# ScalarE takes the feed-forward normalisation and two kT copies; VectorE rotates tile 1 before it

## The chip, the cores and the metric

The kernel runs on one core of one Trainium2 chip. The metric is the device time of one launch in microseconds (us). The core has five engines with their own instruction streams: TensorE (PE, matmuls and transposes into PSUM), VectorE (DVE), ScalarE (ACT), GpSimd (POOL) and SyncE (SP, which issues loads). Each stream runs in the order in which the program was written, and an instruction starts when the semaphores that it waits for have reached their counts.

## The reference, cut to what matters

Two cross-attention blocks and a quantised linear layer come first (the first half of the program, phase A). The second half (phase B) computes, for each of 4 sequences of 512 tokens and 256 channels, two layers of local attention with a gated feed-forward:

```python
h = shift_token(x)                    # half of the channels come from the token before
q, k, v = split(h @ wqkv)             # 8 heads of 64
q, k = rotary_xpos(l2norm(q) * qs, l2norm(k) * ksc)
x = x + local_attention(q, k, v) @ wo
h = shift_token(x)
h = (h - h.mean()) / sqrt(h.var() + 1e-5) * lg + lb
a, g = split(h @ w1 + b1)
x = x + (a * gelu(g)) @ w2 + b2
```

## The kernel before

Phase B is a chain of stages. Each stage but the last runs the attention of one item (a sequence in a layer) together with the feed-forward of the item before; loop_b emits seven such stages and an eighth with a feed-forward alone. A stage works on 4 tiles of 128 tokens (t = 0 to 3). The order of the work is a hand-written list, sequence_b (L174): each engine goes through the list and runs its own handler for each step, so the list is the order on every engine's queue. Steps ("a", ...) belong to the attention, ("f", ...) to the feed-forward.

At the head of a stage each tile t goes through these steps. PE computes q, k and v into PSUM (a_q on PE; q and k in banks 0 and 1 for even tiles, 3 and 4 for odd ones, v in bank 2). ACT squares q and k and copies v out (L1007, L1012). DVE sums the squares (sumsq, L1339), multiplies by the cosines (roped, L1344), applies the floor to the sums (sumsq_f, L1350) and multiplies by the sines (rotated, L1355). POOL takes the inverse root (rnorm, L813). DVE adds roped and rotated into qk (L1374, step "sum"), and POOL scales qk by rnorm (L825). PE turns qk (step "tt", L1552), ACT copies qT (L1020) and DVE copies kT (L1379). PE's a_q of tile t waits for the rotary of tile t-2 to free the banks (rope_done), and DVE's sum of tile t waits until PE has turned tile t-2 (kT_psum).

Between these lie the steps of the feed-forward's LayerNorm. DVE takes statistics (f_ln), PE shifts them by a token (f_sh on PE), DVE aggregates mean and variance (L1466, end of f_sh), POOL takes the inverse root frstd (L749, L751), DVE normalises r1 into hn in eight pieces of 128x128 (f_hn, L1473) with a 1x1 `first` among them (L1477), PE turns hn (f_ft), ACT rounds it to fT_hi (L869) and DVE subtracts for fT_lo (L1108). After the rotary of the four tiles come four softmax windows (scores, maximum, Exp, scaling by POOL at L831, transposes, values), with the feed-forward's gate, up and down products spread among them. POOL's f_res (L849, r2 = r1 + b2) stands between the rotary and the first window. The next stage starts from the down product and the last output projection.

Of the kernel before, what the change touches and what calls it, by code (L numbers as in the profile page):

```python
# [233 lines left out]
def build(nc, io, phases="ABC"):  # L234
    with ExitStack() as ctx:
# [3 lines left out]
        def signal(name, per):  # L239
            return Signal(ctx.enter_context(nc.semaphore(name)), per)  # L240
# [122 lines left out]
        first = at(123200, "first", [1, 1])  # L363
# [141 lines left out]
        first_done = signal("first_done", 1)  # L505
# [4 lines left out]
        f_rstd = signal("f_rstd", 1)  # L510
# [218 lines left out]
        def _(pool):  # L729
# [136 lines left out]
        def _(act):  # L866
# [237 lines left out]
        def _(dve):  # L1104
# [339 lines left out]
            if "B" in phases:  # L1444
# [618 lines left out]
```

## Time and profile before

| | |
|---|---|
| median of 3 runs | 1383.75 us (1377.93 to 1384.61) |
| profiled execution, its own time | 1372.22 us |
| its span, first to last instruction | 1370.4 us |
| busy share of PE, DVE, ACT, POOL | 81%, 63%, 44%, 33% |
| granted TensorE clock, mean | 0.883 |
| phase B in the span | from about 612 us |
| phase B: PE, DVE, ACT, POOL busy in those 758 us | 623, 474, 327, 336 us |

The seven stages take about 97 to 114 us each (612 to 709, ..., 1218 to 1316), the last one 54 us. Times of a stage are read from the span's start; the sixth, 1118 to 1218 us, is read closely below. A busy share over the whole span tells little here, because at the head of a stage the engines hand a tile from one to the next.

### The profile page before, as it was taken

What the parts mean: (1) busy time and instruction counts of PE and PEld (TensorE: products, weight loads), DVE (VectorE), ACT (ScalarE), POOL (GpSimd) and SP (SyncE); (2) the same over time, 40 slices, a digit from 0 to 9 for tenths busy, and PEclk for the clock granted to TensorE, in tenths of its full rate; (3) what the DMA queues carried; (4) which work ended last, traced back from release to release, by engine and by line L of the source; (5) the groups of instructions that cost most, each with busy time, mean ns of one, the idle gap of its engine ahead of it and who ended that gap; (6) DMA issues with size and microseconds to landing.
All of it is one profiled execution on the core that took longest, in us unless ns stands there. A gap on an engine that the chain in (4) does not pass through costs nothing.

```text
span 1370.4 us, 19139 instructions
## 1 busy us (share of the span) xinstructions
PE 1115.7 (81%) x6618; PEld 796.7 (58%) x6618; DVE 867.5 (63%) x2238; ACT 597.6 (44%) x1275; POOL 453.9 (33%) x347
## 2 busy tenths in 40 slices
PE   5558889889988789877878897897978887887867
PEld 4445445545444443566666685675776676675756
DVE  3646776776786675449538558568538548548643
ACT  3213455455464447523623634635533624624611
POOL 2320220320221211207416517426407517427512
PEclk8868899799796887969999999998979999999978
DMA  3032023113132100110000001000110100000000
GB/s 119 12 69 44 13 56 58 43 44 52 36 109 47 39 32 17 62 55 13 19 17 1 31 17 55 23 32 20 47 55 0 47 17 23 23 15 31 0 31 16
DMA packets 25950, 49.27 MB, mean 36 GB/s; under 512 B 6288, under 2 KB 17040, under 8 KB 25872
## 3 DMA queue, kind: packets, MB, share of 16 engines
q1 hardware_dynamic: 18960, 39.88, 11.2%
q10 hardware_dynamic: 6912, 8.39, 1.8%
q8 instruction: 44, 0.72, 0.2%
q14 instruction: 34, 0.28, 0.1%
HBM read 27.02 MB, written 8.39 MB: 26 GB/s over the span
## 4 chain that ended last, share of the span: by engine, by line
PE 54%; DVE 21%; ACT 9%; issue 7%; POOL 4%; SPq 1%; DMA 1%; ACTq 0%; DVEq 0%; POOLq 0%
PE bank L1538 11%; PE bank L1539 9%; PE bank L1540 9%; PE bank L1787 4%; PE bank L1552 4%; PE bank L1676 4%; PE bank L1709 4%; PE bank L1777 3%; DVE nmax L1278 3%; PE bank L1769 2%; ACT prob L1029 2%; DVE sumsq L1339 2%; POOL rnorm L813 1%; DVE roped L1344 1%; DVE rotated L1355 1%
## 5 line engine op out<-in xcount | busy, mean ns | idle before, releaser
L1278 DVE TENSOR_REDUCE nmax<-bank 128x1 f32<-128x512 f32 x256 | 167.9, 682 | 47.5 <-PE bank L1676 46.9
L977 ACT ACTIVATE p<-bank 128x512 f32<-128x512 f32 x256 | 146.1, 595 | 106.6 <-PE bank L1696 104.2
L813 POOL TENSOR_TENSOR rnorm<-sumsq_f,half_neg 128x16 f32<-128x16 f32 x32 | 92.9, 2902 | 276.9 <-DVE sumsq_f L1350 276.9
L831 POOL TENSOR_TENSOR prob<-prob,erec 128x512 f32<-128x512 f32 (+1 forms) x128 | 121.7, 953 | 165.7 <-DVE erec L1398 163.6
L1676 PE MATMUL bank<-kstack,qstack 48*128 48x512 f32 x256 | 125.4, 538 | 50.5 <-DVE nmax L1278 34.0
L1676 PEld LDWEIGHTS bank<-kstack,qstack 48*128 48x128 f32 x256 | 48.7, 206 | 139.9 <-DVE nmax L1278 87.0
L1696 PE MATMUL bank<-qstack,kstack 50*128 50x512 f32 x256 | 127.1, 540 | 0.6 <-ACT p L977 0.6
L1538 PE MATMUL bank<-wqkv_hi,hT_hi 128*128 128x512 f32 x192 | 88.6, 461 | 43.4 <-DVE hT_lo L1108 21.5
L749 POOL TENSOR_TENSOR vareps<-meanvar,ln_eps 128x4 f32<-128x4 f32 x16 | 3.2, 199 | 289.1 <-DVE meanvar L1117 289.1
L1538 PE MATMUL bank<-fT_hi,w_hi 128*128 128x512 f32 x192 | 86.2, 449 | 11.9 <-DVE gelu L1493 10.4
L1777 PE MATMUL bank<-identx,prob 128*128 128x128 f32 x448 | 65.2, 285 | 32.6 <-ACT probT L2004 18.8
L1539 PE MATMUL bank<-wqkv_lo,hT_hi 128*128 128x512 f32 x192 | 84.3, 439 | 0.0
L1540 PE MATMUL bank<-wqkv_hi,hT_lo 128*128 128x512 f32 x192 | 83.9, 437 | 0.0
L1709 PE MATMUL bank<-p,v 128*32 128x512 f32 x512 | 82.8, 724 | 0.0
L1777 PEld LDWEIGHTS bank<-identx,prob 128*128 128x128 f32 x448 | 48.9, 143 | 55.0 <-issue 34.3
L1539 PE MATMUL bank<-fT_lo,w_hi 128*128 128x512 f32 x192 | 80.0, 417 | 0.0
L1540 PE MATMUL bank<-fT_hi,w_lo 128*128 128x512 f32 x192 | 79.6, 415 | 0.0
L1029 ACT ACTIVATE prob<-roped,nmax 128x256 f32<-128x256 f32 (+1 forms) x128 | 60.2, 472 | 37.2 <-DVE nmax L1390 37.1
L854 POOL TENSOR_TENSOR hidT_lo<-gelu,hidT_hi 128x512 fp32r<-128x512 f32 x48 | 61.6, 1284 | 44.7 <-DVE hidT_hi L1496 44.7
L1769 PE MATMUL bank<-kT,qT 64*128 64x256 f32 (+1 forms) x512 | 67.4, 378 | 10.3 <-DVE rotated L1355 5.2
L1538 PEld LDWEIGHTS bank<-wqkv_hi,hT_hi 128*128 128x128 f32 x192 | 41.8, 218 | 57.7 <-DVE rotated L1355 21.8
L1029 ACT ACTIVATE prob<-rotated,nmax 128x256 f32<-128x256 f32 (+1 forms) x128 | 60.3, 473 | 29.9 <-DVE nmax L1390 28.1
(259 smaller groups left out, 2913.0 us busy)
## 6 DMA issues: line engine op xcount, KB each, us to landing
kstack<-kpT_hi SPq DMA_DIRECT2D x64, 64.0 KB, 2.3
qstack<-qpT_hi SPq DMA_DIRECT2D x64, 64.0 KB, 2.3
y_in<-stream SPq DMA_DIRECT2D x8, 512.0 KB, 4.8
r<-stream SPq DMA_DIRECT2D x8, 512.0 KB, 3.2
wqkv_raw<-in_wqkv SPq DMA_DIRECT2D x2, 1536.0 KB, 7.7
w_raw<-in_w SPq DMA_DIRECT2D x2, 1536.0 KB, 6.5
xb<-in_x ACTq DMA_DIRECT2D x4, 512.0 KB, 3.8
cb<-in_ctx ACTq DMA_DIRECT2D x4, 512.0 KB, 5.0
```

Source lines behind the costliest of these rows:

```text
L813: pool.tensor_tensor(rnorm[:], sumsq_f[:], half_neg[:], ALU.pow).then_inc(rnorm_done.sem, 1)
L831: pool.tensor_tensor(prob[:, c, :, lo:], prob[:, c, :, lo:], erec[:, n, :].unsqueeze(2).to_broadcast([P, 2, 2 * P - lo]), ALU.mult).then_i ...
L977: act.activation(p1[:, n % XRING, (k % XG) * SEQ:(k % XG + 1) * SEQ], bank[:, 5 + k % 2, :], ACT.Exp).then_inc(p1_done.sem, 1)
L1029: last = act.activation(prob[:, c, i, lo:], masked[c][:, i, lo:], ACT.Exp, bias=nmax[:, n, i:i + 1], scale=-1.0, accum_out=esum[:, n, i:i ...
L1278: dve.tensor_reduce(nmax1[:, qt, col:col + 1], bank[:, 3 + i % 2, :], X_AXIS, ALU.max, negate=True).then_inc(nmax1_done.sem, 1)
L1538: pe.matmul(out, lh, rh, start=start and k == 0, stop=False)
L1539: pe.matmul(out, lh, rl, start=False, stop=False)
L1540: last = pe.matmul(out, ll, rh, start=False, stop=stop and k == n - 1)
L1676: pe.matmul(bank[:, 3 + i % 2, :], qstack[rows, g, jj, tile_of(qt)], kstack[rows, g, jj, :], start=True, stop=True).then_inc(s1_psum.sem, 1)
L1696: pe.matmul(bank[:, 5 + k % 2, :], kstack[rows, g, jj, tile_of(kt)], qstack[rows, g, jj, :], start=True, stop=True).then_inc(s1T_psum.sem, 1)
L1709: last = pe.matmul(bank[32 * j:32 * j + XV, 2, :], v1[:, it % 2, kt, 8 * (j // 2) + 2 * g + j % 2, :], p1[:, (XH * it + n) % XRING, j * SE ...
L1777: last = pe.transpose(bank[:, first_bank + c % 2, tile_of(2 * i + k)], prob[:, c, i, tile_of(k)], ident)
```

## The change

In phase B alone:

- f_hn leaves DVE. ACT does it (the new f_hn): eight Identity activations of 128x128, hn = frstd * r1 + nmr, with per-partition scale and bias.
- For its bias, DVE's f_sh ends with one small instruction more (nmean = -mean, 128x8), and POOL's f_sh with one more (nmr = nmean * frstd, 128x8), which waits for both. PE's product that broadcasts the first column reads nmr instead of `first`, whose instruction goes.
- ACT copies kT of tiles 0 and 1 out of PSUM behind qT (tt_copies); DVE keeps those of tiles 2 and 3.
- In sequence_b the step ("a", "q", 1) stands ahead of ("f", "hn"). On DVE the rotary of tile 1 thus comes straight after the sum of tile 0, and on ACT the squares and v copy of tile 1 come ahead of the normalisation. The rest of the list is written out per engine, with PE's order as it was.

```diff
-    third = [("a", "q", 2), ("f", "ft")]
-    if engine in ("dve", "act"):
-        third.reverse()
-    fourth = [("a", "tt", 0), ("a", "sum", 2), ("a", "q", 3)]
+    seq = [("a", "yt"), ("f", "wo"), ("f", "ln"), ("a", "q", 0), ("f", "sh"), ("a", "sum", 0), ("a", "q", 1), ("f", "hn"), ("a", "sum", 1), ("wo",)]
     if engine == "pe":
-        fourth.reverse()
-    seq = [("a", "yt"), ("f", "wo"), ("f", "ln"), ("a", "q", 0), ("f", "sh"), ("a", "sum", 0), ("f", "hn"), ("a", "q", 1), ("a", "sum", 1), ("wo",), *third,
-           *fourth, ("f", "res"), ("a", "tt", 1), ("f", "gate", 0), ("f", "gate", 1), ("a", "sum", 3)]
+        seq += [("a", "q", 2), ("f", "ft"), ("a", "q", 3), ("a", "tt", 0)]
+    elif engine == "act":
+        seq += [("f", "ft"), ("a", "q", 2), ("a", "tt", 0), ("a", "q", 3)]
+    elif engine == "dve":
+        seq += [("f", "ft"), ("a", "q", 2), ("a", "tt", 0), ("a", "sum", 2), ("a", "q", 3)]
...
+                    pool.wait_ge(nmean_done.sem, nmean_done.at(it, 1))
+                    pool.wait_ge(f_rstd.sem, f_rstd.at(it, 1))
+                    pool.tensor_tensor(nmr[:], nmean[:], frstd[:], ALU.mult).then_inc(f_rstd.sem, 1)
...
+                def f_hn(it):
+                    act.wait_ge(f_rstd.sem, f_rstd.at(it, 2))
+                    for j in range(KD):
+                        for t in range(TT):
+                            n = j * TT + t
+                            last = act.activation(hn[:, t, j * P:(j + 1) * P], r1[:, t, j * P:(j + 1) * P], ACT.Identity,
+                                                  bias=nmr[:, n:n + 1], scale=frstd[:, n:n + 1])
+                        last.then_inc(hn_done.sem, 1)
...
+                def tt_copies(it, t):
+                    a_tt(it, t)
+                    if t < 2:
+                        act.wait_ge(kT_psum.sem, kT_psum.at(it, t + 1))
+                        act.activation(kT[:, :, t * P:(t + 1) * P], bank[:, 6, :].rearrange("p (k n) -> p k n", k=KI), ACT.Copy).then_inc(kT_done.sem, 1)
...
-                def f_hn(it):
-                    dve.wait_ge(f_rstd.sem, f_rstd.at(it, 1))
-                    for j in range(KD):
-                        for t in range(TT):
-                            last = dve.tensor_scalar(hn[:, t, j * P:(j + 1) * P], r1[:, t, j * P:(j + 1) * P], fmeanvar[:, j, t, 0:1],
-                                                     frstd[:, j * TT + t:j * TT + t + 1], ALU.subtract, ALU.mult)
-                        last.then_inc(hn_done.sem, 1)
...
+                    dve.wait_ge(f_meanvar.sem, f_meanvar.at(it, 1))
+                    dve.tensor_scalar(nmean[:], fmeanvar[:].rearrange("p a t c -> p (a t) c")[:, :, 0], -1.0, None, ALU.mult).then_inc(nmean_done.sem, 1)
```

DVE's queue at the head of a stage, before: from the aggregation of the statistics (L1466) through the sum of tile 0 (L1374), the normalisation (L1473, L1477) and the rotary and sum of tile 1 (L1339 to L1374).

```order
L1466 BN_AGGR fmeanvar<-fstats 128x2 x8
L1374 TENSOR_TENSOR qk<-roped,rotated 128x1024 [waits rope_done]
L1473 TENSOR_SCALAR hn<-r1,fmeanvar,frstd 128x128 [waits f_rstd]
L1473 TENSOR_SCALAR hn<-r1,fmeanvar,frstd 128x128 x3
L1477 SCALAR_TENSOR_TENSOR first<-fmeanvar,frstd 1x1
L1473 TENSOR_SCALAR hn<-r1,fmeanvar,frstd 128x128 x4
L1336 REGISTER_ALU
L1339 TENSOR_REDUCE sumsq<-squares 128x16 [waits floor_done,squares_done]
L1344 TENSOR_TENSOR roped<-bank,rope_c 128x1024 [waits summed_done]
L1350 TENSOR_SCALAR sumsq_f<-sumsq 128x16 [waits rnorm_done,sumsq_done]
L1355 TENSOR_TENSOR rotated<-bank,rope_s 128x16x32 x2
L1374 TENSOR_TENSOR qk<-roped,rotated 128x1024 [waits rope_done]
```

The same place of DVE's queue after the change, in the new file's line numbers, some 20 higher:

```order
L1487 BN_AGGR fmeanvar<-fstats 128x2 x8
L1490 TENSOR_SCALAR nmean<-fmeanvar 128x8 [waits f_meanvar]
L1395 TENSOR_TENSOR qk<-roped,rotated 128x1024 [waits rope_done]
L1357 REGISTER_ALU
L1360 TENSOR_REDUCE sumsq<-squares 128x16 [waits floor_done,squares_done]
L1365 TENSOR_TENSOR roped<-bank,rope_c 128x1024 [waits summed_done]
L1371 TENSOR_SCALAR sumsq_f<-sumsq 128x16 [waits rnorm_done,sumsq_done]
L1376 TENSOR_TENSOR rotated<-bank,rope_s 128x16x32 x2
L1395 TENSOR_TENSOR qk<-roped,rotated 128x1024 [waits kT_psum,rope_done]
```

DVE no longer waits for frstd between the two sums: the rotary of tile 1 follows the sum of tile 0, with one small nmean ahead of it.

ACT's queue at the same place before: squares and v of tile 1, then the rounding of the turned hn, tile 2, and qT of tile 0.

```order
L1007 ACTIVATE squares<-bank 128x1024 [waits sumsq_done,qk_psum]
L1012 ACTIVATE val<-bank 128x512 [waits val_psum]
L868 ISA
L869 ACTIVATE fT_hi<-bank 128x512 [waits fT_psum]
L868 REGISTER_ALU
L869 ACTIVATE fT_hi<-bank 128x512 [waits fT_psum]
L1004 REGISTER_ALU
L1007 ACTIVATE squares<-bank 128x1024 [waits sumsq_done,qk_psum]
L1012 ACTIVATE val<-bank 128x512 [waits val_psum]
L1020 ACTIVATE qT<-bank 128x4x128 [waits qT_psum]
```

And after the change:

```order
L1013 ACTIVATE squares<-bank 128x1024 [waits sumsq_done,qk_psum]
L1018 ACTIVATE val<-bank 128x512 [waits val_psum]
L1078 ISA
L1082 ACTIVATE hn<-r1,nmr,frstd 128x128 [waits f_rstd]
L1082 ACTIVATE hn<-r1,nmr,frstd 128x128 x7
L874 REGISTER_ALU
L875 ACTIVATE fT_hi<-bank 128x512 [waits fT_psum] x2
L1010 REGISTER_ALU
L1013 ACTIVATE squares<-bank 128x1024 [waits sumsq_done,qk_psum]
L1018 ACTIVATE val<-bank 128x512 [waits val_psum]
L1026 ACTIVATE qT<-bank 128x4x128 [waits qT_psum]
L1111 ACTIVATE kT<-bank 128x4x128 [waits kT_psum]
```

The normalisation now stands on ACT between v of tile 1 and the rounding of its own turned result, and a kT copy behind qT.

## Rows read from the trace of the kernel before

**Rows 1.** Whom PE waited for, 612 to 1317 us: total us, times, longest.

```profile
PE bank L1538 <- DVE rotated L1355: 20.1, 7, 2.9
```

**Rows 2.** Timeline of PE: start us, us, engine, line, operation, tiles, [idle before <-releaser].

```profile
1138.87 1.32 PE L1552 MATMUL bank<-identx,hn 128*128 128x128 f32 x8
1143.06 0.80 PE L1538 MATMUL bank<-wqkv_hi,hT_hi 128*128 128x512 f32 x1 [2.88 <-DVE rotated L1355]
...
1148.74 1.03 PE L1552 MATMUL bank<-identx,qk 128*128 128x128 f32 x8
```

**Rows 3.** Timeline of DVE, the sixth stage's head.

```profile
1132.71 1.17 DVE L1374 TENSOR_TENSOR qk<-roped,rotated 128x1024 f32<-128x1024 f32 x1
1135.70 2.68 DVE L1473 TENSOR_SCALAR hn<-r,fmeanvar,frstd 128x128 f32<-128x128 f32 x4 [1.81 <-POOL frstd L751]
...
1139.40 1.20 DVE L1339 TENSOR_REDUCE sumsq<-squares 128x16 f32<-128x1024 f32 x1
...
1141.66 0.15 DVE L1350 TENSOR_SCALAR sumsq_f<-sumsq 128x16 f32<-128x16 f32 x1
...
1143.04 1.23 DVE L1374 TENSOR_TENSOR qk<-roped,rotated 128x1024 f32<-128x1024 f32 x1
...
1145.68 1.21 DVE L1339 TENSOR_REDUCE sumsq<-squares 128x16 f32<-128x1024 f32 x1
...
1149.81 0.69 DVE L1379 COPY kT<-bank 128x512 f32<-128x512 f32 x1 [0.52 <-PE bank L1552]
1150.42 1.22 DVE L1374 TENSOR_TENSOR qk<-roped,rotated 128x1024 f32<-128x1024 f32 x1
...
1153.81 0.17 DVE L1350 TENSOR_SCALAR sumsq_f<-sumsq 128x16 f32<-128x16 f32 x1
...
1159.51 2.15 DVE L1496 CAST hidT_hi<-gelu 128x512 fp32r<-128x512 f32 x1
```

**Rows 4.** Timeline of POOL, the same head.

```profile
1130.76 2.91 POOL L813 TENSOR_TENSOR rnorm<-sumsq_f,half_neg 128x16 f32<-128x16 f32 x1 [26.96 <-DVE sumsq_f L1350]
1133.64 0.30 POOL L749 TENSOR_TENSOR fvareps<-fmeanvar,ln_eps 128x8 f32<-128x8 f32 x1
...
1135.62 1.91 POOL L825 TENSOR_TENSOR qk<-qk,rnorm 128x1024 f32<-128x1024 f32 x1
1141.89 2.90 POOL L813 TENSOR_TENSOR rnorm<-sumsq_f,half_neg 128x16 f32<-128x16 f32 x1 [4.36 <-DVE sumsq_f L1350]
...
1158.96 2.41 POOL L849 TENSOR_TENSOR r<-r,b 128x1024 f32<-128x1024 f32 x1
```

**Rows 5.** Instructions of one tile or line: count, then ns least/median/most.

```profile
L1473 DVE TENSOR_SCALAR hn<-r,fmeanvar,frstd x64: 327/331/2354, 622.6 to 1329.1; 128x128 f32<-128x128 f32 x64
...
L1374 DVE TENSOR_TENSOR qk<-roped,rotated x32: 1170/1216/1227, 437.8 to 1254.2; 128x1024 f32<-128x1024 f32 x32
```

**Rows 6.** Groups of ACT by form: count, busy us, mean ns, idle us before <-releaser.

```profile
L1081 ACT ACTIVATE gelu<-bank,b 128x512 f32<-128x512 f32 x48 | 31.8, 686 | 15.8 <-PE bank L1540 13.7 <-POOL hidT_lo L854 1.9
...
L869 ACT ACTIVATE fT_hi<-bank 128x512 fp32r<-128x512 f32 x16 | 9.6, 598 | 54.8 <-PE bank L1552 54.4
...
L941 ACT ACTIVATE p0T<-bank 128x128 f32<-128x128 f32 x4 | 1.1, 282 | 1.1 <-PE bank L1552 1.1
```

**Rows 7.** Timeline of POOL, the second stage: first root and r2 addition.

```profile
721.59 2.91 POOL L813 TENSOR_TENSOR rnorm<-sumsq_f,half_neg 128x16 f32<-128x16 f32 x1 [30.75 <-DVE sumsq_f L1350]
...
751.21 2.41 POOL L849 TENSOR_TENSOR r<-r,b 128x1024 f32<-128x1024 f32 x1
```

**Rows 8.** Timeline of DVE in the last stage, which has no attention.

```profile
1325.19 3.13 DVE L1473 TENSOR_SCALAR hn<-r,fmeanvar,frstd 128x128 f32<-128x128 f32 x4 [2.04 <-POOL frstd L751]
...
1328.30 1.10 DVE L1473 TENSOR_SCALAR hn<-r,fmeanvar,frstd 128x128 f32<-128x128 f32 x4
```

**Rows 9.** Stretches, one core: busy us of PE, PEld, DVE, ACT, POOL, granted clock, DMA.

```profile
1118.00:1218.00 100.00, 83.57 (x560) 68.03 (x557) 64.61 (x190) 44.22 (x104) 46.23 (x33) 0.95 0.06 21
...
1143.00:1146.00 3.00, 2.94 (x7) 2.36 (x8) 2.93 (x7) 0.00 (x0) 2.86 (x2) 0.50 0.00 0
```

More of the change, by code:

```diff
@@ L362, in build @@
         frstd = at(123168, "frstd", [P, 2 * TT])
-        first = at(123200, "first", [1, 1])
+        nmr = at(123200, "nmr", [P, 2 * TT])
+        nmean = at(53888, "nmean", [P, 2 * TT])
         ones_row = at(123232, "ones_row", [1, P])
@@ L504, in build @@
         shift_done = signal("shift_done", 1)
-        first_done = signal("first_done", 1)
+        nmean_done = signal("nmean_done", 1)
         first_psum = signal("first_psum", 1)
@@ L509, in build @@
         f_vareps = signal("f_vareps", 1)
-        f_rstd = signal("f_rstd", 1)
+        f_rstd = signal("f_rstd", 2)
         r2_init = signal("r2_init", 1)
@@ L1467, in f_sh @@
                     last.then_inc(f_meanvar.sem, 1)
-                def f_hn(it):
-                    dve.wait_ge(f_rstd.sem, f_rstd.at(it, 1))
-                    for j in range(KD):
-                        for t in range(TT):
-                            last = dve.tensor_scalar(hn[:, t, j * P:(j + 1) * P], r1[:, t, j * P:(j + 1) * P], fmeanvar[:, j, t, 0:1],
-                                                     frstd[:, j * TT + t:j * TT + t + 1], ALU.subtract, ALU.mult)
-                        last.then_inc(hn_done.sem, 1)
-                        if j == 0:
-                            dve.scalar_tensor_tensor(out=first[:], in0=fmeanvar[0:1, 0, 0, 0:1], scalar=-1.0, in1=frstd[0:1, 0:1],
-                                                     op0=ALU.mult, op1=ALU.mult).then_inc(first_done.sem, 1)
+                    dve.wait_ge(f_meanvar.sem, f_meanvar.at(it, 1))
+                    dve.tensor_scalar(nmean[:], fmeanvar[:].rearrange("p a t c -> p (a t) c")[:, :, 0], -1.0, None, ALU.mult).then_inc(nmean_done.sem, 1)
                 def f_ft(it):
@@ L1513, in emit @@
                 def emit(att, ffn, layer, **weights):
-                    handlers = {("a", "yt"): a_yt, ("a", "q"): a_q, ("a", "sum"): a_sum, ("a", "tt"): a_tt, ("a", "s"): max_chunk, ("a", "rec"): rec_chunk,
-                                ("a", "pt"): prob_chunk, ("a", "pv"): a_pv, ("a", "wo"): a_wo, ("f", "wo"): lambda it: a_wo(it, TT - 1), ("f", "ln"): f_ln, ("f", "sh"): f_sh, ("f", "hn"): f_hn,
+                    handlers = {("a", "yt"): a_yt, ("a", "q"): a_q, ("a", "sum"): a_sum, ("a", "tt"): lambda it, t: a_tt(it, t) if t >= 2 else None, ("a", "s"): max_chunk, ("a", "rec"): rec_chunk,
+                                ("a", "pt"): prob_chunk, ("a", "pv"): a_pv, ("a", "wo"): a_wo, ("f", "wo"): lambda it: a_wo(it, TT - 1), ("f", "ln"): f_ln, ("f", "sh"): f_sh,
                                 ("f", "ft"): f_ft, ("f", "up"): lambda it, m: f_up(it, m, layer), ("f", "down"): f_down,
@@ L1960, in f_ft @@
                         if j == 0:
-                            pe.wait_ge(first_done.sem, first_done.at(it, 1))
-                            pe.matmul(bank[:, 5, 0:1], ones_row[:], first[:], start=True, stop=True).then_inc(first_psum.sem, 1)
+                            pe.wait_ge(f_rstd.sem, f_rstd.at(it, 2))
+                            pe.matmul(bank[:, 5, 0:1], ones_row[:], nmr[0:1, 0:1], start=True, stop=True).then_inc(first_psum.sem, 1)
                         turn(7 - j, [hn[:, t, tile_of(j)] for t in range(TT)]).then_inc(fT_psum.sem, 1)
```

7 lines of the change are left out of this document (5 added, 2 removed).

## Prediction

> **What bounds the kernel now.** Three views were read: whom PE waited for in the second half, then the timelines of PE, DVE and POOL at the head of one stage, then the prices of ACT's forms. PE's longest wait there is for DVE's rotary, 20.1 us in 7 waits [rows 1], one per stage. The sixth stage shows what it is. PE has turned hn from 1138.87, and its projection of tile 3 starts only at 1143.06, after 2.88 us idle [rows 2], since it writes the banks that the rotary of tile 1 must free. DVE rotates tile 1 so late because its queue holds the normalisation ahead of it. It adds tile 0 at 1132.71, then stands 1.81 us until POOL has frstd, then needs until 1139.40 for the eight pieces of hn; only then it sums the squares of tile 1, and reaches its floor (sumsq_f) at 1141.66 [rows 3]. Of these 6.7 us the pieces themselves are little: one takes 331 ns in the median, but one took 2354 ns [rows 5], and in this stage the first four took 2.68 us [rows 3] while POOL scaled qk from 1135.62 to 1137.53 [rows 4]. From the floor on, DVE runs almost without a gap to the floor of tile 3 at 1153.81 [rows 3]. Behind that come, on POOL, the root and scaling of tile 3 and the r2 addition at 1158.96 [rows 4], which holds DVE's cast of hid for 2.15 us [rows 3], and so the softmax windows. So the head of a stage is bound by DVE's queue and POOL behind it; PE and ACT wait. ACT stood idle 54.8 us ahead of the 16 fT_hi copies alone [rows 6].
>
> **The change, part by part (sixth stage; the other six have the same code or the same list).**
>
> *Floor of tile 1.* DVE's sum of tile 0 starts behind nmean, one small instruction with a wait; by the floor's own 0.15 to 0.17 us [rows 3] and a semaphore I put 0.25 us. So it starts at 1132.95 instead of 1132.71, and the next instruction about 1.15 us later, at 1134.1. From the sum of squares to the floor DVE took 1141.66 - 1139.40 = 2.26 us [rows 3]. The floor could then start at 1136.35. But POOL now makes nmr, 0.30 us by the root's small neighbour L749 plus a semaphore of 0.1, so its scaling of tile 0 moves from 1135.62 to about 1136.05 and ends, after 1.91 us [rows 4], at 1137.95. The floor is of hn's kind, one tensor-scalar instruction from SBUF to SBUF, and hn was held beside this very instruction. I take it that the floor is held to the end of it, and starts at 1138.05: 3.6 us earlier than 1141.66. The other end is that so small an instruction is not held: 1136.35, 5.3 us earlier.
>
> *What PE and ACT must deliver meanwhile.* No row shows an Identity with scale and bias from SBUF. A plain 128x128 copy takes 282 ns; a bias operand costs 686 - 598 = 88 ns at 512 columns [rows 6]. With as much again for the scale one piece is 458 ns, and neighbours overlap by about 0.1, so 0.36 each. The bounds: 0.18 each (operands free) and 0.46 each (no overlap), 1.5 and 3.7 us for eight. I take 3.0, nearest to the rows with a bias. From nmr at 1136.05, hn's first half is done at 1137.7 and its second at 1139.15; PE turns it until 1139.8. The rotary of tile 1 is done by 1139.45 (before, 1143.04 - 1141.66 = 1.38 us from its floor to the sum), so PE goes straight on with tile 3. There its clock was granted 0.50 in 1143 to 1146 [rows 9], the 1.2 GHz level, after the 2.88 us without work. With pauses under 1 us instead I expect the full level: those 3 us become 1.5, and the projection's 1148.74 - 1143.06 = 5.68 us [rows 2] become 4.2. PE then turns qk of tile 0 at 1144.0 instead of 1148.74 [rows 2], and ends it at 1145.05, ahead of DVE's sum of tile 2 (1145.7, below). ACT's queue there: hn to 1139.15, fT_hi to 1140.5, squares and v of tile 2 to 1141.9, then qT and kT of tile 0 to 1145.7, squares of tile 3 to 1146.65; DVE asks for the squares of tile 2 at 1142.05 (1138.05 and the 1145.68 - 1141.66 = 4.0 us that lie between), adds tile 2 at 1142.05 + 2.26 + 1.38 = 1145.7, and asks for the squares of tile 3 at 1146.85. So hn and the two kT copies (0.6 each) are hidden, by 0.2 to 0.6 us of cover; if that cover goes, what is late comes straight onto DVE. Of the Exp table that ACT must load again before the first window some 0.5 us are left as well, and behind it POOL's r2 addition covers two more.
>
> *A rule that speaks against moving hn.* The eight pieces cost 8 x 0.331 = 2.6 us on DVE at the median and 3.0 on ACT by the price above. The Trainium skill (ScalarE: Activation LUTs, Rules for kernel authors) says that additions and multiplications belong on VectorE. By that rule alone a stage would lose the difference, 0.4 us. The trace decides for ACT here, because DVE is the queue that the others wait for.
>
> *From the floor of tile 1 to that of tile 3.* Before 1153.81 - 1141.66 = 12.15 us. The wait of 0.52 us for PE ahead of the kT copy goes, as PE is now early, and the copy itself (1150.42 - 1149.81 = 0.61) [rows 3]; the sum of tile 2 must now wait about 0.1 us for the rotary just ahead of it. That gives 11.1 us, 1149.15. POOL's scaling of tile 2 now comes behind its root: floor of tile 2 at 1144.3, root 2.9 us to 1147.4, scaling to 1149.3 [rows 4]. It holds this floor for 0.2 us more: 1149.35.
>
> *A rule on the port that the two share.* The sum of tile 1 ran its 1.23 us from 1143.04 [rows 3] while POOL's root ran from 1141.89 to 1144.79 [rows 4], and no sum of 32 took over 1227 ns [rows 5]. The Trainium skill (SBUF — State Buffer, Who interferes with whom) says that a VectorE instruction with two SBUF inputs is blocked for the whole of a GpSimd instruction that reads SBUF; each of the sums of tiles 1 and 2 would then lose about 1.7 us beside its root. The trace does not agree for the root, which reads 16 columns, so nothing is charged.
>
> *Sum for a stage.* 3.6 (floor) + 0.52 + 0.61 - 0.1 - 0.2 = 4.4 us, and POOL's root, scaling and r2 addition follow unchanged, so the windows start 4.4 us earlier. Nothing in them is edited: tiles 2 and 3 of kT are copied by DVE as before, and the loads are issued relative to the same steps.
>
> *Seven stages.* From POOL's first root to its r2 addition the sixth stage took 1158.96 - 1130.76 = 28.20 us [rows 4], the least of the seven; the second took 29.62 [rows 7], the most; together they are 201.3, which is 3.9 over seven times 28.20. Where PE came later than in the sixth stage that excess should go too, since PE no longer decides. But in the fourth stage ACT rounds a weight (wo) behind hn, two copies of about 0.6 us, 1.3 us in all. So 7 x 4.4 + 3.9 - 1.3 = 33.4 us.
>
> *The last stage* has no attention. DVE's hn ran from 1325.19 to 1329.40 [rows 8]; ACT starts it 0.4 us later and needs 3.05, to 1328.65: 0.8 us.
>
> Sum: 34 us. The profiled execution would take 1372.2 - 34 = 1338 us; the median of the runs shown lies 11.5 us above that execution, and I subtract the same 34 us from it: 1350 us.
>
> **The rivals.**
>
> (1) *The floors are not held by POOL.* Then DVE reaches the rotary of tile 1 some 1.7 us earlier, but the subtraction of fT_lo then waits for ACT (fT_hi at 1140.5), and DVE sums the squares of tile 2 at 1141.45 instead of 1142.05; with the second hold gone too, 0.8 us per stage: 1350 - 6 = 1344 us. For it speaks that the instruction is tiny and never met a large POOL instruction before; against it hn's 2354 ns.
>
> (2) *ACT becomes the bound.* If a piece costs 0.46 us and the first is held behind POOL's scaling as DVE's was, hn ends at 1141.7, the squares of tile 2 at 1143.9 (1.9 us late) and those of tile 3 0.4 later still: 2.2 us of the 4.4 go in each stage. 1350 + 7 x 2.2 = 1365 us. Against it: Exp reads and writes SBUF beside POOL's multiplications all through the windows.
>
> (3) *The head is not what decides.* If the turned hn and not the rotary held PE and DVE after all, the tile 1 order would bring nothing. It needs hn on ACT to take 6 us, twice what I take. 1384 us.
>
> (4) *Slower: the clock.* The stages run at a mean granted clock of 0.95 with 83.6 of 100 us PE busy [rows 9]. If the new rhythm gave PE short pauses that end in the 1.2 GHz level more often, each stage would pay 83.6 x (0.95/c - 1). It eats the 4.4 us at c = 0.90; at 0.85 it costs 9.8 us a stage, and 1350 + 7 x 9.8 = 1419 us. Against it: the change removes a pause.
>
> **How the numbers follow.** Forecast 0.58 (1350), (1) 0.14, (2) 0.18, (3) 0.04, (4) 0.06. The forecast is the likeliest case. The range holds it with (1) and most of (2): 1340 to 1365. What a measurement of this kernel can tell from no change is about 0.5%, 7 us: faster by more has 0.90, within it 0.04, slower 0.06.
>
> **What would show it.** Right: PE's wait for rotated ahead of the projection of tile 3 falls from 2.9 us to under 0.5; the floor of tile 1 shows about 1.7 us; the eight Identities take about 3 us; from POOL's first root to the r2 addition some 23.8 us instead of 28.2; DVE has no gap from the floor of tile 1 to the first maximum. Wrong: DVE waiting for the squares of tile 2 (2), a floor of 0.15 us beside POOL's scaling (1), a first window whose start moved and whose end did not, or granted clocks under 0.93 in the stages (4).

## The result, and the profile after

The changed kernel took 1335.68 us (median of 4 runs, 1328.53 to 1344.02) beside 1380.84 for the kernel before (4 runs, 1373.4 to 1384.61): ratio 0.9682, 95% interval [0.9609, 0.9754]. That is faster, as forecast, but 4 us under the low end of the range (1340 to 1365). Here and below, medians and ranges hold all runs, while ratios and their intervals leave out those in a slower state, so a ratio need not be the quotient of two medians. The profiled execution took 1334.41 us, with a span of 1332.6; before it was 1372.2, with 1370.4. So the profiled executions differ by 37.8 us, and the forecast's sum was 34.

Where they went is read from POOL's rows. The first root of the program's second half, the first root and the r2 addition of every stage, and the last stage's first small instruction (fvareps) cut the span into pieces:

| piece of the span, us | before | after | difference | forecast |
| --- | --- | --- | --- | --- |
| start to the first root (first half, not edited) | 617.8 | 617.9 | +0.1 | 0 |
| seven heads, first root to r2 addition | 201.3 | 167.5 | -33.8 | -33.4 |
| between the heads, and from the seventh to the last stage | 504.2 | 502.5 | -1.7 | 0 |
| last stage, from fvareps on | 47.2 | 44.8 | -2.4 | -0.8 |

The sixth stage after, PE's timeline (start us, us, engine, line, operation, tiles, [idle before <-releaser]):

```profile
1110.94 0.66 PE L1564 MATMUL bank<-identx,hn 128*128 128x128 f32 x4
1112.10 0.66 PE L1564 MATMUL bank<-identx,hn 128*128 128x128 f32 x4 [0.50 <-ACT hn L1082]
1112.51 0.48 PE L1550 MATMUL bank<-wqkv_hi,hT_hi 128*128 128x512 f32 x1
...
1116.79 1.03 PE L1564 MATMUL bank<-identx,qk 128*128 128x128 f32 x8
1118.65 1.06 PE L1564 MATMUL bank<-identx,qk 128*128 128x128 f32 x8 [0.83 <-ACT kT L1111]
```

The 2.88 us for rotated [rows 2] are gone: tile 3's projection (1112.51) follows straight on hn's second half. It takes 1116.79 - 1112.51 = 4.28 us instead of 5.68, since the granted clock there is 1.00, the 2.4 GHz level, where it was 0.50 [rows 9]. Stretches of the kernel after (us, then busy us of PE, PEld, DVE, ACT, POOL, granted clock, DMA):

```profile
1090.00:1190.00 100.00, 84.00 (x573) 68.60 (x571) 64.44 (x182) 49.22 (x116) 46.72 (x34) 0.97 0.07 25
1112.00:1115.00 3.00, 2.90 (x15) 2.45 (x16) 2.97 (x6) 2.53 (x5) 2.86 (x2) 1.00 0.00 0
```

Whom PE waits for in the second half after, 612 to 1290 us (total us, times, longest):

```profile
PE bank L1789 <- ACT probT L2016: 20.5, 7, 3.3
...
PE bank L1564 <- ACT kT L1111: 5.8, 7, 0.8
...
PE bank L1564 <- ACT hn L1082: 3.8, 7, 0.6
```

The first place of [rows 1] (20.1 us for rotated, ahead of tile 3's projection) has fallen out; what replaces it at that point in a stage is 0.5 us for hn on ACT. Timelines of DVE, POOL and ACT of the same head:

```profile
1106.68 1.21 DVE L1360 TENSOR_REDUCE sumsq<-squares 128x16 f32<-128x1024 f32 x1
...
1108.94 1.78 DVE L1371 TENSOR_SCALAR sumsq_f<-sumsq 128x16 f32<-128x16 f32 x1
...
1111.94 1.23 DVE L1395 TENSOR_TENSOR qk<-roped,rotated 128x1024 f32<-128x1024 f32 x1
...
1113.38 1.29 DVE L1129 TENSOR_TENSOR fT_lo<-bank,fT_hi 128x512 fp32r<-128x512 f32 x2
1114.59 1.21 DVE L1360 TENSOR_REDUCE sumsq<-squares 128x16 f32<-128x1024 f32 x1
...
1118.23 1.22 DVE L1395 TENSOR_TENSOR qk<-roped,rotated 128x1024 f32<-128x1024 f32 x1
1119.46 1.22 DVE L1360 TENSOR_REDUCE sumsq<-squares 128x16 f32<-128x1024 f32 x1
...
1121.72 0.34 DVE L1371 TENSOR_SCALAR sumsq_f<-sumsq 128x16 f32<-128x16 f32 x1
...
1127.11 2.68 DVE L1508 CAST hidT_hi<-gelu 128x512 fp32r<-128x512 f32 x1
...
1130.98 0.80 DVE L1508 CAST hidT_hi<-gelu 128x512 fp32r<-128x512 f32 x1
```

```profile
1103.40 2.91 POOL L816 TENSOR_TENSOR rnorm<-sumsq_f,half_neg 128x16 f32<-128x16 f32 x1 [27.34 <-DVE sumsq_f L1371]
1106.28 0.54 POOL L752 TENSOR_TENSOR fvareps<-fmeanvar,ln_eps 128x8 f32<-128x8 f32 x1
...
1108.78 1.91 POOL L828 TENSOR_TENSOR qk<-qk,rnorm 128x1024 f32<-128x1024 f32 x1
1110.85 2.90 POOL L816 TENSOR_TENSOR rnorm<-sumsq_f,half_neg 128x16 f32<-128x16 f32 x1 [0.16 <-DVE sumsq_f L1371]
...
1127.11 2.40 POOL L855 TENSOR_TENSOR r<-r,b 128x1024 f32<-128x1024 f32 x1
...
1138.38 1.04 POOL L834 TENSOR_TENSOR prob<-prob,erec 128x512 f32<-128x512 f32 x1 [3.76 <-DVE erec L1419]
```

```profile
1108.86 3.19 ACT L1082 ACTIVATE hn<-r,nmr,frstd 128x128 f32<-128x128 f32 x8 [1.99 <-POOL nmr L850]
...
1113.29 1.02 ACT L1013 ACTIVATE squares<-bank 128x1024 f32<-128x1024 f32 x1
...
1118.39 1.03 ACT L1013 ACTIVATE squares<-bank 128x1024 f32<-128x1024 f32 x1
```

The floor of tile 1 starts at 1108.94 and ends only with POOL's scaling (1108.78 + 1.91): 1.78 us for an instruction of 0.17. From POOL's first root to the r2 addition the head takes 1127.11 - 1103.40 = 23.71 us, where it took 28.20 [rows 4]. The profile shows no wait of DVE from the floor of tile 1 to the first maximum. The first cast of hid, beside the r2 addition, takes 2.68 us (before 2.15, [rows 3]).

### The profile page after: what moved, and what is told of

Read it like the earlier page. It is cut to its first block, busy times and chain, and to the rows that moved or that the text cites. A ratio compares the mean times of both kernels' runs of the same rounds, so it can differ in the third digit from the quotient of the medians.

```text
span 1332.6 us, 19148 instructions
## 1 busy us (share of the span) xinstructions
PE 1101.9 (83%) x6614; PEld 788.1 (59%) x6618; DVE 841.9 (63%) x2160; ACT 628.6 (47%) x1353; POOL 457.8 (34%) x355
## 4 chain that ended last, share of the span: by engine, by line
PE 54%; DVE 18%; ACT 12%; POOL 6%; issue 6%; SPq 1%; DMA 1%; ACTq 0%; POOLq 0%; DVEq 0%
PE bank L1550 11%; PE bank L1551 9%; PE bank L1552 9%; PE bank L1799 4%; PE bank L1564 4%; PE bank L1721 4%; PE bank L1688 4%; DVE nmax L1299 3%; PE bank L1789 3%; PE bank L1781 2%; POOL rnorm L816 2%; ACT prob L1035 2%; ACT hn L1082 1%; SPq L610 1%; PE bank L1641 1%
## 5 line engine op out<-in xcount | busy, mean ns | idle before, releaser
L1550 PE MATMUL bank<-wqkv_hi,hT_hi 128*128 128x512 f32 x192 | 83.0, 432 | 24.5 <-DVE hT_lo L1129 22.6
L1551 PE MATMUL bank<-wqkv_lo,hT_hi 128*128 128x512 f32 x192 | 79.2, 412 | 0.0
L1552 PE MATMUL bank<-wqkv_hi,hT_lo 128*128 128x512 f32 x192 | 79.1, 412 | 0.0
L1035 ACT ACTIVATE prob<-rotated,nmax 128x256 f32<-128x256 f32 (+1 forms) x128 | 60.3, 472 | 28.4 <-DVE nmax L1411 26.5
L1799 PE MATMUL bank<-probT,val 128*64 128x128 f32 x896 | 59.9, 288 | 12.2 <-ACT probT L2017 9.0
```

The lines of the kernel that those rows point to most:

```text
L1035: last = act.activation(prob[:, c, i, lo:], masked[c][:, i, lo:], ACT.Exp, bias=nmax[:, n, i:i + 1], scale=-1.0, accum_out=esum[:, n, i:i ...
L1550: pe.matmul(out, lh, rh, start=start and k == 0, stop=False)
L1551: pe.matmul(out, lh, rl, start=False, stop=False)
L1552: last = pe.matmul(out, ll, rh, start=False, stop=stop and k == n - 1)
```

## The experiments

For all of them, "heads" is the second row of the table above (seven heads, before 201.29 us, after 167.45), "stages" is everything from the first root of the second half to the last stage's fvareps (before 705.4 us, after 669.9), both taken from the profiled execution, since the times alone spread by more than one per cent.

**The two kernels again, many runs.** No edit. Is the distance of 11.5 us between the median of before and its profiled execution a property of the kernel, or the spread of its runs?

> The kernel before, once more. Theory (spread): the prediction missed mostly because the profiled execution of before (1372.2 us) lay low among its runs and I carried its distance of 11.5 us to the median over to the changed kernel; the spread of 1373 to 1385 us goes with the granted clock, so another profile should lie at another place of the spread while the seven heads (first root to r2 addition on POOL) stay at 28.2 to 29.6 us, 201 in all. Rival (a gain outside the heads): the runs of before lie close to one value, and their profile shows nothing that could move by 10 us.

> The changed kernel, once more. Theory (spread): against before in the same call the gain is 34 to 39 us, a ratio of 0.972 to 0.976; the heads add up to 167 to 168 us in this profile too. Rival (a gain outside the heads of about 10 us that I left out): the ratio stays at 0.968 or below, 44 us or more.

Before: 1374.43 us (12 runs, 1366.06 to 1382.64), and the runs beside it 1374.5 (23 runs, 1360.85 to 1386.03), ratio 0.9998 [0.9962, 1.0034]. After: 1336.87 (6 runs, 1321.48 to 1339.66), ratio 0.9697 [0.9646, 0.9749]. So the kernel before lies at 1374.5, 2.3 us above its profiled execution, and the three runs shown (1377.93 to 1384.61) were high ones. The new profile of before (1373.99) lies only 1.8 us from the first; it is the 35 timed runs that show the spread. The ratio of the kernel after lies between the 0.972 expected and the rival's 0.968, and its interval holds both; the medians differ by 37.6 us, as expected (34 to 39). The heads repeat: 201.17 before and 167.41 after, within 0.1 us of the first profiles. What varies most is the first half, which no kernel here edits; between the heads and from the seventh to the last stage, two profiles of the kernel after differ by 2.3 us (stages 669.9 and 672.3). Three kernels, the same stretch of 500 us (columns as above), with the start of their first root in the second half at 607.84, 617.78 and 623.57 us:

One of the experiments below (late r2 addition, single run):

```profile
100.00:600.00 500.00, 423.90 (x2300) 235.67 (x2301) 341.81 (x751) 246.75 (x484) 89.80 (x72) 0.87 0.20 47
```

The kernel before:

```profile
100.00:600.00 500.00, 434.55 (x2298) 240.59 (x2298) 335.62 (x736) 242.75 (x480) 89.81 (x72) 0.85 0.20 46
```

Another experiment (late r2 addition, kT copies on DVE):

```profile
100.00:600.00 500.00, 434.95 (x2267) 238.86 (x2266) 334.74 (x734) 240.91 (x478) 89.59 (x72) 0.84 0.20 46
```

The granted clock goes 0.87, 0.85, 0.84 as the first half gets longer. The same 500 us hold 751 DVE instructions in the first and 734 in the last.

**The order alone.** The kernel before, with DVE's hn put behind tile 1's rotary; hn and the kT copies stay on DVE:

```diff
-    seq = [..., ("a", "q", 0), ("f", "sh"), ("a", "sum", 0), ("f", "hn"), ("a", "q", 1), ("a", "sum", 1), ("wo",), *third,
+    seq = [..., ("a", "q", 0), ("f", "sh"), ("a", "sum", 0), ("a", "q", 1), ("f", "hn"), ("a", "sum", 1), ("wo",), *third,
```

> Before, with the order alone changed: the rotary of tile 1 ahead of the normalisation, which DVE still does, and kT on DVE. Theory: DVE holds the floor of tile 1 beside POOL's scaling, then does the eight pieces without a hold, so the squares of tile 2 come 1.8 us earlier and the wait for PE ahead of the kT copy goes (0.5): 2.3 us a stage, 16 us in all, heads of about 26 us. Rival: the pieces are now held by POOL's root of tile 1 (2.9 us) as they were by the scaling; then 0.6 us a stage, 4 to 8 us in all. If the order were the whole gain: 34 us.

1355.9 us (4 runs, 1344.56 to 1362.17), ratio 0.9843 [0.9779, 0.9906]. Heads 187.4: 13.9 us of the 33.8, with the sixth at 26.60 (about 26 expected). Its DVE timeline, sixth stage:

```profile
1121.07 1.50 DVE L1350 TENSOR_SCALAR sumsq_f<-sumsq 128x16 f32<-128x16 f32 x1
...
1123.68 1.10 DVE L1473 TENSOR_SCALAR hn<-r,fmeanvar,frstd 128x128 f32<-128x128 f32 x4
1124.78 1.10 DVE L1473 TENSOR_SCALAR hn<-r,fmeanvar,frstd 128x128 f32<-128x128 f32 x4
```

Behind tile 1's floor the pieces no longer meet POOL's scaling and take 1.10 us for four, not 2.68 [rows 3]; POOL's root of tile 1, which runs beside them from 1122.70 for 2.97 us, does not hold them; the rival supposed that it would. But they still stand, with 2.1 us, between tile 1's rotary and its sum. And the wait for PE ahead of the kT copy, which I expected to go, grew from 0.52 us [rows 3] to 1.20:

```profile
1133.23 0.69 DVE L1379 COPY kT<-bank 128x512 f32<-128x512 f32 x1 [1.20 <-PE bank L1552]
```

So the order is worth less than half of the heads' gain, and taking hn off DVE on top of it the rest. The stages as a whole shrank by less, 705.4 - 696.6 = 8.8 us, since the six stretches between the heads took 443.7 us instead of 438.4; whether the edit did that, or the spread of unedited work, stays open.

**ACT alone.** The kernel after, with the sequence entry of the LayerNorm back in its old place, on every engine (ACT keeps its two kT copies):

```diff
-    seq = [..., ("a", "sum", 0), ("a", "q", 1), ("f", "hn"), ("a", "sum", 1), ("wo",)]
+    seq = [..., ("a", "sum", 0), ("f", "hn"), ("a", "q", 1), ("a", "sum", 1), ("wo",)]
```

> The changed kernel with the old place of the step: ACT does hn, but ahead of the squares and v copy of tile 1. Theory: the squares of tile 1 come after hn (0.9 us later than before on DVE's floor), PE waits for v of tile 1, and only the two kT copies and the wait ahead of them are saved: 0 to 1 us a stage, so within 7 us of before. Rival: that DVE is rid of hn is what pays, wherever it stands: 15 to 25 us faster than before.

1369.58 us (10 runs, 1365.13 to 1379.71), ratio 0.9979 [0.9942, 1.0015]: no difference that can be told. Heads 204.8, stages 706.1 (before 705.4). The wait has changed its name, as the list of PE's waits of this kernel shows:

```profile
PE bank L1550 <- ACT val L1018: 31.0, 7, 4.5
```

ACT stands at hn until nmr is there, and its squares and copy of tile 1 stand behind hn, so PE waits for val (4.5 us) where it waited for rotated (2.9). Without the order, moving hn only moves the block to ACT's queue. The two parts of the change are not a sum of two gains: order alone gives 13.9 us of heads, ACT alone loses 3.5, both give 33.8.

**kT copies back on DVE.** The kernel after without ACT's two kT copies; DVE makes all four (lines shortened):

```diff
                 def tt_copies(it, t):
                     a_tt(it, t)
-                    if t < 2:
-                        act.wait_ge(kT_psum.sem, kT_psum.at(it, t + 1))
-                        act.activation(kT[...], bank[:, 6, :]..., ACT.Copy).then_inc(kT_done.sem, 1)
...
-                    handlers = {..., ("a", "tt"): lambda it, t: a_tt(it, t) if t >= 2 else None, ...
+                    handlers = {..., ("a", "tt"): a_tt, ...
```

> The changed kernel with the kT copies of tiles 0 and 1 back on DVE. Theory: DVE's queue is the bound of the head, so the copy of tile 0 costs its 0.6 us in each stage: heads of 24.3 us instead of 23.7, 4 us in all; the copy of tile 1 comes after the floor of tile 3 and delays only the first maximum, which waits for nothing then. Rival: the copies were hidden, heads stay at 23.7.

One run, 1331.86 us. Heads 168.45, 1.0 us more than after, so the copy is worth 0.14 us a stage and not the 0.61 that I booked. The expected head of 24.3 us was missed: the sixth took 23.85. The DVE timeline shows why the copy is worth so little:

```profile
1113.97 0.16 DVE L1368 TENSOR_SCALAR sumsq_f<-sumsq 128x16 f32<-128x16 f32 x1
1115.25 0.68 DVE L1397 COPY kT<-bank 128x512 f32<-128x512 f32 x1
1115.85 1.21 DVE L1392 TENSOR_TENSOR qk<-roped,rotated 128x1024 f32<-128x1024 f32 x1
1116.98 1.21 DVE L1357 TENSOR_REDUCE sumsq<-squares 128x16 f32<-128x1024 f32 x1
1119.24 0.16 DVE L1368 TENSOR_SCALAR sumsq_f<-sumsq 128x16 f32<-128x16 f32 x1
```

From the floor of tile 2 to the sum it takes 1.88 us, after 1118.23 - 1116.84 = 1.39 (the floor of tile 2 after starts at 1116.84): DVE does gain 0.5. Then the gain is spent. In the kernel after, the sum of squares follows 1.23 us behind the sum instead of 1.13, since ACT's squares of tile 3, queued behind the kT copy, end only at 1118.39 + 1.03 = 1119.42. And the floor of tile 3 comes early enough to meet POOL's scaling (0.34 us instead of 0.16). Those take 0.3 of the 0.5. The stages are 3.5 to 5.9 us longer than in the two profiles of after, most of it between the heads; with the late addition (below) no such difference appears.

**hn twice.** The kernel after, and ACT writes every piece of hn a second time, into a buffer that is free there; nothing reads that copy:

```diff
+                            act.activation(gelu[:, j, t * P:(t + 1) * P], r1[:, t, j * P:(j + 1) * P], ACT.Identity,
+                                           bias=nmr[:, n:n + 1], scale=frstd[:, n:n + 1])
                             last = act.activation(hn[:, t, j * P:(j + 1) * P], r1[:, t, j * P:(j + 1) * P], ACT.Identity,
```

> The changed kernel with ACT's eight Identities done twice (the first time into a tile that is free then). Theory: ACT's cover is 0.2 to 0.6 us, so of the 3.1 us more some 2.6 to 3.0 come onto DVE's squares of tile 2 and 3: heads of 26.3 to 26.7 us, 18 to 21 us, and 3 us in the last stage. Rival: ACT is far from the bound and hides them: heads within 0.5 us of 23.7.

One run, 1369.7 us. Heads 198.5: (198.52 - 167.45) / 7 = 4.4 us a stage for 3.1 us more on ACT. The cover was small, as expected, but the heads of 28.4 us lie above the 26.3 to 26.7 expected: in the heads the price is more than one for one. Over the whole stages (697.6 us) it is 25 to 28 us, 3.6 to 4.0 a stage. DVE's timeline:

```profile
1138.31 0.69 DVE L1131 TENSOR_TENSOR fT_lo<-bank,fT_hi 128x512 fp32r<-128x512 f32 x1 [2.21 <-ACT fT_hi L875]
1139.49 0.69 DVE L1131 TENSOR_TENSOR fT_lo<-bank,fT_hi 128x512 fp32r<-128x512 f32 x1 [0.49 <-ACT fT_hi L875]
1140.40 1.22 DVE L1362 TENSOR_REDUCE sumsq<-squares 128x16 f32<-128x1024 f32 x1 [0.22 <-ACT squares L1013]
...
1145.24 1.23 DVE L1397 TENSOR_TENSOR qk<-roped,rotated 128x1024 f32<-128x1024 f32 x1 [1.22 <-PE bank L1566]
```

The waits are 2.21 + 0.49 + 0.22 = 2.9 us for ACT, and then 1.22 more for PE, which the expectation did not have. That last one starts at PE, which here stood 1.78 and 2.04 us for hn. Its projection of tile 3, from 1138.47 on, ran at a granted clock of 0.76 in 1138 to 1145, and qk was turned 5.6 us behind its start, where it was 4.3 after.

**The floor freed.** The kernel after, with the floor as a reduction over a pair, in place of a tensor-scalar instruction. The sum of squares goes into the pair's first element, and the second holds the floor's constant:

```diff
-                    dve.tensor_scalar(sumsq_f[:], sumsq[:], NORM_FLOOR, None, ALU.max)
+                    dve.tensor_reduce(sumsq_f[:], sumsq2[:], X_AXIS, ALU.max)
```

> The changed kernel with the floor done as a reduction (maximum over each sum and a stored constant) instead of a tensor-scalar instruction. Theory: the floor is held for 1.6 us by POOL's scaling only because it is of the form that needs the port, and the reduction is not: it takes under 0.2 us, tile 1's rotary comes 1.6 us earlier, but ACT's fT_hi and squares of tile 2 then decide, so heads shrink by only 0.3 to 0.8 us, 2 to 6 us in all. Rival: any DVE instruction from SBUF to SBUF is held; heads unchanged at 23.7. Second rival: all of the hold comes back, 1.6 us a stage.

One run, 1337.89 us. Heads 165.7, 0.25 us a stage less, just under the 0.3 to 0.8 expected. Its DVE timeline:

```profile
1110.20 0.17 DVE L1372 TENSOR_REDUCE sumsq_f<-sumsq 128x16 f32<-128x32 f32 x1
...
1113.82 0.69 DVE L1130 TENSOR_TENSOR fT_lo<-bank,fT_hi 128x512 fp32r<-128x512 f32 x1 [0.54 <-ACT fT_hi L876]
1114.69 0.69 DVE L1130 TENSOR_TENSOR fT_lo<-bank,fT_hi 128x512 fp32r<-128x512 f32 x1 [0.18 <-ACT fT_hi L876]
1115.60 1.22 DVE L1361 TENSOR_REDUCE sumsq<-squares 128x16 f32<-128x1024 f32 x1 [0.22 <-ACT squares L1014]
```

The floor takes 0.17 us although POOL's scaling runs from 1110.04 to 1111.94, so the hold is real and belongs to the form of the instruction. The Trainium skill (SBUF — State Buffer, Who interferes with whom) says that tensor_scalar can enter the modes that need the port shared with GpSimd and that tensor_reduce on this chip never does; the 1.78 us and the 0.17 agree. Of the 1.6 us that DVE gains at the floor 0.9 are waited away behind it (0.54 + 0.18 + 0.22), for ACT, and the sum and POOL's root beside it take longer (last section). This is what my rival 1 supposed. In the changed kernel the floors are held, and freeing them gives 0.25 us a stage, not the 0.8 of that rival.

**The r2 addition behind the first window.** In the kernel after, the first cast (2.68 us) and the first probabilities stand beside or behind POOL's r2 addition, so I moved it:

```diff
-    seq += [("f", "res"), ("a", "tt", 1), ("f", "gate", 0), ("f", "gate", 1), ("a", "sum", 3)]
+    seq += [("a", "tt", 1), ("f", "gate", 0), ("f", "gate", 1), ("a", "sum", 3)]
...
-    seq.extend([("f", "gate", 2), ("f", "gate", 3)])
+    seq.extend([("f", "res"), ("f", "gate", 2), ("f", "gate", 3)])
```

> The changed kernel with POOL's r2 addition moved from ahead of the first softmax window to behind it, where POOL stands idle for 3.8 us. Theory: the addition ends the head, since it holds DVE's cast of hid (2.7 us in the sixth stage) and the scalings of the first window; without it there the cast takes about 0.8 us and each stage wins 1.9 to 2.3 us, 13 to 16 us in all. Rival: the window waits for ACT's tables and PE anyway, and under 0.5 us a stage comes of it; or the addition holds a DVE instruction at its new place and gives the gain back there.

> The changed kernel with POOL's addition to r2 put behind the first window of softmax work instead of ahead of it, timed in rounds. One look gave 1311.5 us, with the second half of the program (from the first root on) 12.9 us shorter than in the changed kernel. If that gain is one of the second half and not of the granted clock of the unchanged first half, the median of many runs lies 11 to 15 us under the changed kernel's 1336.9: 1322 to 1326 us, ratio to the kernel before 0.962 to 0.965, and the second half is again 700 to 704 us. If the one look was mostly a lucky first half (it was the shortest of all, 607.8 us), the median is 1330 or more.

The single run gave 1311.52 us, with stages 655.1, that is 14.8 less than after. Timed: 1321.16 (6 runs, 1309.51 to 1331.66), ratio 0.962 [0.957, 0.967], stages 655.5. The timelines of the timed kernel, DVE and POOL:

```profile
1114.45 0.90 DVE L1508 CAST hidT_hi<-gelu 128x512 fp32r<-128x512 f32 x1
...
1116.54 0.47 DVE L1508 CAST hidT_hi<-gelu 128x512 fp32r<-128x512 f32 x1
```

```profile
1112.59 1.91 POOL L828 TENSOR_TENSOR qk<-qk,rnorm 128x1024 f32<-128x1024 f32 x1
...
1119.82 2.35 POOL L855 TENSOR_TENSOR r<-r,b 128x1024 f32<-128x1024 f32 x1
1123.62 1.04 POOL L834 TENSOR_TENSOR prob<-prob,erec 128x512 f32<-128x512 f32 x1 [1.45 <-DVE erec L1419]
```

From the start of tile 3's scaling to the second window's first probabilities: 1123.62 - 1112.59 = 11.03 us; after, 1138.38 - 1125.24 = 13.14. These 2.1 us a stage are what DVE's first two casts lose less: (2.68 - 0.90) + (0.80 - 0.47) = 2.11. The first is held beside the addition itself; the second ran beside a later POOL instruction (hidT_lo), which the addition had pushed back. The window's later maxima stand behind these casts on DVE, and ACT's Exp waits for the maxima (3.37 and 1.11 us after, 1.58 and 0.78 here), so the chain runs through DVE. The addition now runs in the time in which POOL waited for the second window (3.76 us after, 1.45 here).

**The late addition with the other edits, and on the kernel before.** The same move, with the floor freed, with the kT copies on DVE, and in the kernel before.

> The same with tile 1's floor taken by an instruction that POOL's scaling does not hold. Alone that was worth 0.21 us in a stage, since ScalarE's squares of tile 2 end the same wait soon after. The two places are 15 us apart, so the gains add: 0.2 x 7 = 1.5 us under the version without it, 1321 to 1325 us. The rival, that the r2 addition's old place made the floor's hold unimportant, would give more than 3 us.

> The same as the version with the late r2 addition, but all kT copies on VectorE as in the kernel before. With the addition in its old place the copies' engine was worth 0.15 us in a stage: 1 us more than the version with ScalarE's copies, so nothing that the times can tell (1323 to 1327 us). In the second half the difference is under 6 us. If the copies were worth the 0.6 us in a stage of the prediction, 4 us more.

> The kernel before with only POOL's r2 addition moved behind the first window. There the first cast of the window took 2.15 us, in the changed kernel 2.68, and 0.89 once the addition was moved. If the addition costs through that cast alone, the saving is 2.15 - 0.89 = 1.3 us in each of 7 stages and the last, 9 to 10 us: 1364 to 1366 us, ratio 0.993. If the late addition only helps where the head of the stage is already short, nothing comes of it: 1374.

| kernel | runs | median us | ratio to before | stages us |
| --- | --- | --- | --- | --- |
| after, late addition | 6 | 1321.16 | 0.962 [0.957, 0.967] | 655.5 |
| and floor freed | 6 | 1327.74 | 0.9639 [0.9579, 0.9698] | 654.2 |
| and kT on DVE (floor as after) | 4 | 1321.71 | 0.963 [0.9581, 0.968] | 654.5 |
| before, late addition | 4 | 1350.44 | 0.9843 [0.9806, 0.9881] | 689.0 |

The times can't tell the first three apart: their intervals overlap, and their stages lie within 1.3 us, less than the 2.3 us by which two profiles of the kernel after differ. The freed floor's median is above its forecast of 1321 to 1325; its gain shows only from POOL's first root to the r2 addition, where all stages but the fourth are 0.16 to 0.21 us shorter than without it, as expected (0.2). Over the same stretch the kT copies on DVE cost 0.2 to 0.3 us in these stages (0.15 expected).

The last row missed my expectation (1364 to 1366): the move takes 16.4 us from the stages of the kernel before, not 9 to 10. That the addition costs through DVE's cast was right, but I had taken 0.89 us for the freed cast and left out the second one. Before:

```profile
1162.85 0.79 DVE L1496 CAST hidT_hi<-gelu 128x512 fp32r<-128x512 f32 x1
```

Before, with the late addition:

```profile
1146.66 0.43 DVE L1496 CAST hidT_hi<-gelu 128x512 fp32r<-128x512 f32 x1
...
1148.27 0.47 DVE L1496 CAST hidT_hi<-gelu 128x512 fp32r<-128x512 f32 x1
```

With the 2.15 us of the first cast [rows 3] that is (2.15 - 0.43) + (0.79 - 0.47) = 2.04 us, and from the start of tile 3's scaling to the second window's first probabilities it takes 1155.35 - 1144.25 = 11.10 us instead of 1170.25 - 1157.10 = 13.15, 2.05 less. Seven times that is 14.4 of the 16.4 us; where the other 2 went is not settled.

With the addition late, the original change is worth 689.0 - 655.5 = 33.5 us of stages, and 705.4 - 669.9 = 35.5 without it, so the two moves are nearly independent. The kernel after with the late addition beats both kernels: its interval [0.957, 0.967] overlaps the changed kernel's [0.9646, 0.9749] only at the edge, and its stages are 14.5 us shorter.

## Why the prediction was right in its mechanism and wrong in its number

*The bound.* Right. PE's wait for rotated ahead of tile 3's projection is gone; ACT alone, which leaves tile 1's rotary behind the LayerNorm, brought nothing.

*The floor of tile 1.* Right. It was held to the end of POOL's scaling, for 1.78 us; forecast "about 1.7". Counted from the first root, its end was due 7.4 us in and came 7.3 us in.

*hn on ACT.* Right within 0.2 us: 3.19 for eight pieces, forecast 3.0. A piece took 477 to 495 ns, and neighbours follow each other by 0.39 (3.19 less the last piece's 0.48, over 7), at the upper side of 0.18 to 0.46. The Trainium skill (ScalarE: Activation LUTs, Rules for kernel authors) puts additions and multiplications on VectorE; by that rule alone a stage would have lost 0.4 us. With the new order the trace decides against it. In the old order ACT alone lost 204.79 - 201.29 = 3.5 us of heads, but by stage that is anything from 0.9 us gained to 1.4 lost, through the waits behind hn, so it does not show that price.

*The clock.* Right. From 620 to 1280 us the granted clock was 0.96 on the mean, where it was 0.94 before, so rival 4 fell; only the fourth stage lay under 0.93 (0.91), and it did so before too (0.88). And the projection of tile 3 took 4.28 us (forecast 4.2).

*The sums beside the root.* Right that nothing was to be charged: the sum at 1111.94 took 1.23 us beside the root of 1110.85 to 1113.75. The rule in the Trainium skill (SBUF — State Buffer, Who interferes with whom) that such a sum is blocked for a whole GpSimd instruction is not what this pair shows.

*The kT copy.* Mis-sized: "and the copy itself (1150.42 - 1149.81 = 0.61)" was booked in full, and even net of the 0.1 and 0.2 that I set against it 0.3 was left; it is worth 0.14 (kT copies back on DVE). The sum for a stage still came out close, 4.49 in the sixth for 4.4. Counted from the first root, the end of tile 1's floor came 3.73 us earlier (forecast 3.6), from there to the end of tile 3's floor it took 0.83 less (forecast 0.52 + 0.61 - 0.1 - 0.2), and from there to the r2 addition 0.07 more. With the kT copies back on DVE the second of these ways already took 0.62 less, where the wait alone had been booked at 0.52; so the rest of that way brought what the copy did not.

*ACT's cover.* Right for tile 2: "0.2 to 0.6 us". After, its squares end at 1114.31, 0.28 us ahead of DVE's sum of them. For tile 3 nothing was left: its squares end as DVE asks, and the sum comes 0.1 us late. Doubling hn passed on 4.4 us for 3.1. So rival 2 was a real danger, of the right mechanism, that needed more ACT time than there is.

*The stages and the last.* Heads 33.8 us, forecast 33.4. The last stage gave 2.4, forecast 0.8: from fvareps to its projection it took 1332.47 - 1323.22 = 9.25 us before and 1295.98 - 1287.80 = 8.18 after, so 1.07 belong to the edit. The rest need not be the edit's: in four profiles with one and the same last stage (after, its repeat, kT copies on DVE, the floor freed) this piece took 44.80, 44.77, 44.83 and 47.46 us. The 1.7 us between the heads are unedited work too, and within what repeats show (437.3 and 439.7 us in the six stretches between the heads for the same kernel after).

*Where the number failed.* The step that put the time outside its range is "the median of the runs shown lies 11.5 us above that execution, and I subtract the same 34 us from it: 1350 us". The profiled execution's own forecast, 1338 us, was 3.6 us above the 1334.41 measured. But the 11.5 us were a property of those three runs and not of the kernel: with 23 runs the kernel before stands 2.3 us above its profiled execution, and the kernel after 2.5 above its own (1336.87 and 1334.41). Whether chance or the chip that they ran on made the three high is not settled; later runs of the kernel before on three chips gave 1374.5 (median of 23), 1371.18 (of 11) and 1365.09 (one run). In the result itself the median lay 1335.68 - 1334.41 = 1.3 us above the profiled execution, so this step alone took the forecast some 10 us too high. 1338 + 2.3 = 1340, the low end of the range, and the 3.6 us by which the profiled execution came out under 1338 are the terms above: heads 0.4, last stage 1.6, between the heads 1.7, less 0.1 in the first half. I also built the low end of the range on rival 1 and the same high median, so the range did not cover that step at all.

## What to carry to other kernels

In a queue that others wait for, ask first what stands ahead of the needed step and only then which engine could do it: the order alone gave 13.9 us of heads, the other engine alone nothing, both together 33.8. When an engine takes over work, look for what is queued behind it there, since small covers (here 0.3 us) decide whether a price is nothing or more than one for one. And put a forecast against the profiled execution; carry it to a median only as far as that median's own spread is known, which three runs do not show.

## What the runs showed that was not expected

*The unedited half makes most of the spread.* Its length went from 607.8 to 623.6 us between profiled executions with a granted clock from 0.87 to 0.84 in the same 500 us, while the heads of one kernel repeated to 0.1 us. For gains under one per cent the sum of the edited pieces in a trace tells more than medians of a few runs, as long as the pieces beside them are added up too (order alone).

*DVE holds POOL too.* fvareps takes 0.20 us in the last stage of the kernel before (at 1323.22, with DVE idle) and 0.54 after, at 1106.28, while the sum of tile 0 ran from 1105.54 for 1.22 us. In the kernel with the freed floor, the root of tile 1 began at 1112.10, inside the sum that ran from 1111.61 for 1.42 us:

```profile
1112.10 3.68 POOL L817 TENSOR_TENSOR rnorm<-sumsq_f,half_neg 128x16 f32<-128x16 f32 x1 [0.16 <-POOL qk L829]
```

It took 3.68 us instead of 2.90, about as much more as the sum had left (1113.03 - 1112.10 = 0.93). The Trainium skill (SBUF — State Buffer, Who interferes with whom) says that the instruction issued first keeps the port that DVE and POOL share; these two rows agree, and no run was made for it.

*One addition, two held casts.* One POOL addition of 2.4 us ahead of the softmax window cost 2.1 us up to the second window in both kernels (read in the sixth stage), as much as two casts on DVE lost: one beside the addition itself, one beside the POOL instruction that it had pushed back. The first alone would have been 1.7 to 1.8.
